# Numerators of a linear-attention layer alternating between column halves of TensorE, the state update in halves, and the products of routing logits and row places in two column halves

### What is the reference?

```python
# linear attention, chunk by chunk; S is 8x8 for each head, z has 8 numbers
A = jnp.einsum('bhid,bhjd->bhij', q, k) * mask
num = jnp.einsum('bhij,bhjd->bhid', A, v) + jnp.einsum('bhid,bhde->bhie', q, S)
den = jnp.sum(A, axis=-1) + jnp.einsum('bhid,bhd->bhi', q, z) + EPS
out = num / den[..., None]
S = S + jnp.einsum('bhjd,bhje->bhde', k, v)
z = z + jnp.sum(k, axis=2)
# routing
logits = xt @ Wg
probs = jax.nn.softmax(logits, axis=-1)
topw, topi = jax.lax.top_k(probs, TOP_K)
```

### What was edited?

- `lin_numer` goes through the eight pairs of heads and, for each, writes first to one column half (first sequence), then to the other (second sequence). The products with the state come behind both. The products and their operands are the same.
- `lin_state` computes each sequence's k'v in two halves: heads 0 to 7 against heads 0 to 7 into partitions 0 to 63, and heads 8 to 15 against heads 8 to 15 into partitions 64 to 127. The two blocks off the diagonal, which the mask set to zero, are no longer computed. There are two groups of four sequences in place of three groups; VectorE masks each in two halves of 64 partitions, and adds to the state in two halves of 64 partitions. The calls of the third group go away, in TensorE's and VectorE's lists, and the second group stands mostly where the third stood.
- `moe_route` (logits) and `place` (row places and counts) write each product in two column halves, 64 columns of weights each.

The core of the diff; other hunks move the calls of `lin_state` in the same way in the later chunks and adapt counts in waits.

```diff
@@ -46,6 +46,7 @@
 FC = FF // 128
 HV = HD + 1
 NP = H // 2
+HALF_STATE = HD * HV
 GROUPS = ((6,), (7, 8), (9, 10), (11, 12), (13, 14))
 SPARSE = [r for group in GROUPS for r in group]
 DENSE = [r for r in range(2 * NCH) if r not in SPARSE]
...
@@ -196,11 +197,11 @@
         q_bd = prod_mem[:, 0:HD * NT].rearrange("p (h t) -> p h t", h=HD)
         phi_q = prod_mem[:, HD * NT:(HD + 1) * NT]
         v_bd = sb("v_bd", [128, B, NP, 2, HV])
-        att_size, ktok_size, state_size = 2 * NP * 2 * CH, B * D, B * H * HV
+        att_size, ktok_size, state_size = 2 * NP * 2 * CH, B * D, B * HALF_STATE
         att = hist_mem[:, 0:att_size].rearrange("p (k r b i t) -> p k r b i t", k=2, r=2, b=2, i=4)
         k_tok = hist_mem[:, att_size:att_size + ktok_size].rearrange("p (b f) -> p b f", b=B)
         dstate = hist_mem[:, att_size + ktok_size:att_size + ktok_size + state_size].rearrange(
-            "p (b h e) -> p b h e", b=B, h=H)
+            "p (b h e) -> p b h e", b=B, h=HD)
         state = sb("state", [128, B, H, HV])
         den = sb("den", [128, J, H])
         rden = sb("rden", [128, J, H])
...
@@ -1801,8 +1802,9 @@
                 if split:
                     pe.wait_ge(xT_rest, n + 1)
                 for j in range(J):
-                    last = nc.tensor.matmul(bank[:, MB, E * j:E * j + E], xfT[:, 128 * j:128 * j + 128], wg[:],
-                                            start=True, stop=True)
+                    for q in range(2):
+                        last = nc.tensor.matmul(bank[64 * q:64 * q + 64, MB, E * j:E * j + E],
+                                                xfT[:, 128 * j + 64 * q:128 * j + 64 * q + 64], wg[:], start=True, stop=True)
                 last.then_inc(routed, 1)
 
             def moe_up(n, e):
...
@@ -2022,25 +2024,24 @@
                     pe.wait_ge(v_ready, 2 * (c + 1))
                     pe.wait_ge(ktok_ready, 2 * min(c + 1, NCH - 1))
                     if c:
-                        pe.wait_ge(state_ready, c)
+                        pe.wait_ge(state_ready, 2 * c)
                 if j == 1 and c:
                     routed_away(NCH + c)
                 elif j == 1:
                     pe.wait_ge(odd_scaled, EV * N1)
                 if j >= 2:
                     pe.wait_ge(lin_ready, J * c + j - 1)
-                for p in range(2):
-                    b = 2 * j + p
-                    o = bank[64 * p:64 * p + 64, numer_bank(c, j), 0:H * HV]
-                    for r in range(2):
-                        for i4 in range(4):
-                            n = 4 * r + i4
-                            last = nc.tensor.matmul(o[:, 2 * HV * n:2 * HV * n + 2 * HV], att[:, j % 2, r, p, i4],
-                                             v_bd[:, b, n].rearrange("p r e -> p (r e)"), start=(n == 0),
-                                             stop=(c == 0 and n == NP - 1), skip_group_check=True)
-                    if c:
-                        last = nc.tensor.matmul(o, phi_q[:, CH * b:CH * b + CH], state[:, b].rearrange("p h e -> p (h e)"),
-                                         start=False, stop=True, skip_group_check=True)
+                o = [bank[64 * p:64 * p + 64, numer_bank(c, j), 0:H * HV] for p in range(2)]
+                for n in range(NP):
+                    for p in range(2):
+                        last = nc.tensor.matmul(o[p][:, 2 * HV * n:2 * HV * n + 2 * HV], att[:, j % 2, n // 4, p, n % 4],
+                                                v_bd[:, 2 * j + p, n].rearrange("p r e -> p (r e)"), start=(n == 0),
+                                                stop=(c == 0 and n == NP - 1), skip_group_check=True)
+                if c:
+                    for p in range(2):
+                        b = 2 * j + p
+                        last = nc.tensor.matmul(o[p], phi_q[:, CH * b:CH * b + CH], state[:, b].rearrange("p h e -> p (h e)"),
+                                                start=False, stop=True, skip_group_check=True)
                 last.then_inc(numer, 1)
 
             def lin_state(c, k):
...
@@ -2048,11 +2049,14 @@
                 if k == 0:
                     pe.wait_ge(lin_ready, J * c + J - 1)
                 else:
-                    pe.wait_ge(state_masked, 3 * c + k)
-                for b in range(3 * k, min(3 * k + 3, B)):
-                    o = bank[:, TB, H * HV * (b % 3):H * HV * (b % 3) + H * HV]
-                    last = nc.tensor.matmul(o, k_tok[:, b], v_bd[:, b].rearrange("p n r e -> p (n r e)"),
-                                            start=True, stop=True)
+                    pe.wait_ge(state_masked, 4 * c + 2 * k)
+                for b in range(4 * k, 4 * k + 4):
+                    at = HALF_STATE * (b % 4)
+                    for r in range(2):
+                        rows = slice(64 * r, 64 * r + 64)
+                        last = nc.tensor.matmul(bank[rows, TB, at:at + HALF_STATE], k_tok[:, b, rows],
+                                                v_bd[:, b, 4 * r:4 * r + 4].rearrange("p n r e -> p (n r e)"),
+                                                start=True, stop=True)
                 last.then_inc(state_parts, 1)
 
             def lin_transpose(c):
...
@@ -2075,10 +2079,16 @@
                 k, g = SPARSE.index(r), GROUP_OF[r]
                 pe.wait_ge(selected, SELECT_OPS * (k + 1))
                 pe.wait_ge(consts, CONSTS)
-                nc.tensor.matmul(place_at, before[:], mask[:, slot(r)], start=True, stop=False, skip_group_check=True)
-                last = nc.tensor.matmul(place_at, every[:], ahead[:, slot(r), 0:J], start=False, stop=True, skip_group_check=True)
+                halves = slice(0, 64), slice(64, 128)
+                for h in halves:
+                    nc.tensor.matmul(place_at[h], before[:, h], mask[:, slot(r)], start=True, stop=False, skip_group_check=True)
+                for h in halves:
+                    last = nc.tensor.matmul(place_at[h], every[:, h], ahead[:, slot(r), 0:J], start=False, stop=True,
+                                            skip_group_check=True)
                 if r == GROUPS[g][-1]:
-                    last = nc.tensor.matmul(count_at, every[:], ahead[:, slot(r), J], start=True, stop=True, skip_group_check=True)
+                    for h in halves:
+                        last = nc.tensor.matmul(count_at[h], every[:, h], ahead[:, slot(r), J], start=True, stop=True,
+                                                skip_group_check=True)
                 last.then_inc(positioned, 1)
 
             experts = {}
...
@@ -2181,9 +2191,8 @@
             tile_turn(0)
             lin_state(0, 0)
             moe_transpose(7)
+            moe_route(7)
             lin_state(0, 1)
-            moe_route(7)
-            lin_state(0, 2)
             tile_turn(1)
             lin_values(1)
             tile_up(0)
...
@@ -2997,15 +3000,18 @@
                    ).then_inc(lin_ready, 1)
 
             def lin_state(c, k):
-                dve.wait_ge(state_parts, 3 * c + k + 1)
-                nb = min(3, B - 3 * k)
-                tt(dstate[:, 3 * k:3 * k + nb].rearrange("p b h e -> p b (h e)"),
-                   bank[:, TB, 0:nb * H * HV].rearrange("p (b f) -> p b f", b=nb),
-                   bc(state_mask[:].rearrange("p h e -> p (h e)"), 1, nb), ALU.mult).then_inc(state_masked, 1)
-                if k == 2:
-                    dve.wait_ge(state_masked, 3 * (c + 1))
+                dve.wait_ge(state_parts, 2 * c + k + 1)
+                for r in range(2):
+                    rows = slice(64 * r, 64 * r + 64)
+                    tt(dstate[rows, 4 * k:4 * k + 4].rearrange("p b h e -> p b (h e)"),
+                       bank[rows, TB, 0:4 * HALF_STATE].rearrange("p (b f) -> p b f", b=4),
+                       bc(state_mask[rows, HD * r:HD * r + HD].rearrange("p h e -> p (h e)"), 1, 4), ALU.mult).then_inc(state_masked, 1)
+                if k == 1:
                     dve.wait_ge(numer, J * (c + 1))
-                    tt(state[:], state[:], dstate, ALU.add).then_inc(state_ready, 1)
+                    for r in range(2):
+                        own = state[64 * r:64 * r + 64, :, HD * r:HD * r + HD].rearrange("p b h e -> p b (h e)")
+                        dve.wait_ge(state_masked, 4 * (c + 1) - 1 + r)
+                        tt(own, own, dstate[64 * r:64 * r + 64].rearrange("p b h e -> p b (h e)"), ALU.add).then_inc(state_ready, 1)
 
             def lin_residual(c):
                 dve.wait_ge(lin_projected, c + 1)
...
@@ -3146,13 +3152,12 @@
             lin_out(0, 3)
             lin_state(0, 0)
             lin_phi_low(1)
-            lin_state(0, 1)
             moe_rank(7)
             select(7)
             lin_phi(1)
             rows(7)
             gates(7)
-            lin_state(0, 2)
+            lin_state(0, 1)
             lin_residual(0)
             lin_xf(0)
             lin_att(1, 0)
```

(25 more changed lines are left out.)

### What does the profiler show before the change?

How to read it: one execution, slowest core, us unless ns; L and a number is a source line. 1 busy time by engine, 2 the same in 40 slices (tenths; PEclk the granted TensorE clock), 3 DMA queues, 4 the chain that set the end, 5 groups by cost and what they waited for, 6 DMA issues and landing times.

```text
span 781.0 us, 17059 instructions
## 1 busy us (share of the span) xinstructions
PE 651.1 (83%) x5202; PEld 540.2 (69%) x5202; DVE 592.3 (76%) x1684; ACT 480.9 (62%) x1270; POOL 480.8 (62%) x550
## 2 busy tenths in 40 slices
PE   4835375897998979877887999999999999979897
PEld 3514153676776868666676678878888898969786
DVE  4587989889899999989976878678776856734335
ACT  3974648789798978936475663727365364543442
POOL 2027999599798989989558416017425713371554
PEclk9967576999999999989889999999999999989999
DMA  6231130402305031130100345426353554564642
GB/s 221 71 90 36 38 88 13 125 15 57 97 1 138 13 97 41 23 115 1 56 12 14 115 120 156 133 58 181 116 153 99 155 152 127 154 183 126 167 154 78
DMA packets 106766, 73.99 MB, mean 95 GB/s; under 512 B 44992, under 2 KB 94656, under 8 KB 106432
## 3 DMA queue, kind: packets, MB, share of 16 engines
q1 hardware_dynamic: 102080, 63.58, 28.1%
q0 software_dynamic: 4608, 9.45, 4.3%
HBM read 45.47 MB, written 27.53 MB: 93 GB/s over the span
## 4 chain that ended last, share of the span: by engine, by line
PE 29%; ACT 5%; DMA 4%; SPq 4%; issue 3%; POOL 3%; DVE 3%; DVEq 0%; ACTq 0%; POOLq 0%
PE bank L2038 5%; PE bank L2124 4%; PE bank L2103 3%; PE bank L2004 3%; POOL s_xs L954 3%; ACT prod_mem L1309 2%; PE bank L2152 2%; PE bank L2054 2%; PE bank L1838 1%; PE bank L2042 1%; PE bank L1866 1%; PE bank L2094 1%; SPq L625 1%; DMA s_ys<-q_p 1%; SPq L628 1%
## 5 line engine op out<-in xcount | busy, mean ns | idle before, releaser
L1838 PE MATMUL bank<-w,hid 128*128 128x128 f32 x768 | 103.2, 292 | 24.9 <-DVE y_even L2723 12.4
L1838 PEld LDWEIGHTS bank<-w,hid 128*128 128x128 f32 x768 | 98.5, 206 | 34.9 <-issue 13.1
L886 POOL TENSOR_TENSOR oq_mem<-hist_mem,q_t 128x384 f32<-128x384 f32 (+1 forms) x96 | 101.4, 1092 | 0.0
L1177 ACT ACTIVATE hid<-bank 128x512 f32<-128x512 f32 x112 | 62.6, 595 | 33.0 <-PE bank L1818 32.3
L2124 PE MATMUL bank<-w,wv 128*128 x448 | 62.9, 284 | 4.8 <-ACT q_p L1356 3.7
L2038 PEld LDWEIGHTS bank<-v_bd,hist_mem 128*64 128x64 f32 x1024 | 59.7, 140 | 9.9 <-issue 9.1
L1747 PE MATMUL bank<-xnT_h,wtap_h 128*128 128x512 f32 x104 | 50.0, 480 | 19.2 <-DVE qkv L2545 10.3
L2591 DVE TENSOR_REDUCE hist_mem<-hist_mem 128x64 f32<-128x320 f32 x128 | 62.2, 486 | 3.4
L2124 PEld LDWEIGHTS bank<-w,wv 128*128 128x128 f32 x448 | 56.1, 196 | 9.8 <-issue 9.6
L2038 PE MATMUL bank<-v_bd,hist_mem 128*64 128x18 f32 x1024 | 62.6, 214 | 0.1
L954 POOL DMA_INDIRECT s_xs<-xf,row_at x40 | 39.6, 990 | 34.2 <-DVE row_at L3047 22.9
(11 more groups left out here) (303 smaller groups left out, 1867.8 us busy)
## 6 DMA issues: line engine op xcount, KB each, us to landing
hid<-in_w SPq DMA_DIRECT2D x72, 128.0 KB
s_qkv<-qkv SPq DMA_DIRECT2D x24, 256.0 KB, 3.4
pin<-s_xs SPq DMA_DIRECT2D x76, 64.0 KB
pin<-s_qkv SPq DMA_DIRECT2D x16, 256.0 KB, 2.8
kk<-in_w SPq DMA_DIRECT2D x30, 128.0 KB
s_ys<-q_p SPq DMA_DIRECT2D x28, 128.0 KB
s_ys<-q_t SPq DMA_DIRECT2D x28, 128.0 KB
s_xs<-zeros SPq DMA_DIRECT2D x40, 64.0 KB
```

The source lines that it names most:

```text
L886: tt(oq[:, :, j, :, 0:HD], s_at, bc(turned[:, n, j], 2, HD), ALU.mult).then_inc(o_part, 1)
L1177: nc.scalar.activation(hid[:, e % 2, f], bank[:, ZB + f, :], ACT.Relu).then_inc(hid_ready, 1)
L1838: last = nc.tensor.matmul(bank[:, y_bank(e, wide), tokens], hid[:, e % 2, f, tokens], w2[:, e, f], start=(f == 0), stop=(f == FC - 1))
```

### How fast was the old version?

| | |
|---|---|
| time, median of 3 runs | 779.74 us (778.51 to 789.27) |
| the profiled execution, its own time | 782.75 us |
| its span | 781.0 us |
| PE busy | 651.1 us (83%) |
| PEld busy | 540.2 us (69%) |
| DVE busy | 592.3 us (76%) |
| ACT busy | 480.9 us (62%) |
| POOL busy | 480.8 us (62%) |
| granted TensorE clock, mean | 0.926 of full speed |

### Did it help?

Faster: a run takes 1.0% less time than it did.

| | before | after |
|---|---|---|
| time, median of 20 runs | 779.49 us (772.98 to 789.27) | 775.25 us (764.01 to 779.92) |
| ratio, 95% interval | | 0.9896 (0.9868 to 0.9924) |
| profiled execution, its own time (span) | 782.75 us (781.0) | 766.92 us (765.2) |
| PE busy | 651.1 us | 620.9 us |

The ratio leaves out executions more than 1.5% above the fastest of their kernel. The pair of profiled executions differs by 15.8 us, twice that; it is read for where time goes and not for how much.

What follows compares the result with a forecast made beforehand. TensorE was taken as the bound of the second stage. Numerators 22 us, state about 7 and logits and places at most 2 made some 30 us gross; two thirds, 19 us, gave 761 us, range 751 to 773.

Steps and rivals of the forecast that it cites:

- The mechanism, alternating column halves: Numerator pieces: the weight load is what is paid and overlaps when halves alternate, 61 ns falling towards the value projection's 36.
- the 30 us in all: Whole kernel: numerators, state update, logits and places together save some 30 us of TensorE's time, gross.
- the premise that TensorE is the bound all through the second stage: Second stage, 430 to 690 us: TensorE is the bound, busy 29.48 of 30 us in 560 to 590 us.
- Not all reaches the end ... I take two thirds: Whole kernel: waits for masks, VectorE, scatters and tile loads absorb part of some 30 us; 19 us arrive.
- 0.7 us a step, 32 steps: Numerators and state products of each second-stage step: 0.7 us less a step, 22 us over 32 steps.
- The bound of about 2.5 us for a step: Chain of scores, mask and scores through one pair of banks: a step can't fall below about 2.5 us from 3.19.
- VectorE at 22 of 26 us per chunk: Second-stage chunks: VectorE, this busy, will with scatters and tile loads end more of TensorE's waits.
- About 7 us over 7 chunks: State update: 32 pieces at about 40 ns take 1.3 us a chunk in place of 2.5, about 7 us in all.
- Logits and places bring 2 us at most: Routing logits and row places, written in two column halves: a saving of 2 us at most.

### Why was the prediction wrong?

The forecast was 761 us, 19 us less; the change brought 7.3 us in the mean over all executions, 1.0% by the ratio. TensorE's granted clock has two levels, and each microsecond that an execution spends at the lower one ("half clock") goes with 0.355 us more of its time. At equal half clock the kernel after takes 769.9 us against 780.3, 10.4 us less; it spends 9 us more at half clock. **The main cause: of 30 us less on TensorE, about 10 shortened the kernel, and about 3 of these went with TensorE's clock. TensorE was the bound only by a margin smaller than what was taken from it.**

- **The mechanism, alternating column halves, was right.** A numerator piece takes 36 ns where it took 61, 36.6 us for 1,024 in place of 62.6. That it would cost what the value projection's pieces cost, 36 ns, held to the nanosecond, and so did the 30 us in all: PE's busy time fell from 651.1 to 620.9. Trainium skill, "TensorEngine Tiling (Array Packing)", section Key Properties, says that different tiles of the array can load weights and multiply in parallel; the trace agrees, since with all 128 rows in use the price of a piece fell by 25 ns as soon as the column half changed from piece to piece.
- **The step that failed is the premise that TensorE is the bound all through the second stage, and with it "Not all reaches the end ... I take two thirds".** The share of two thirds was a guess laid over the sum; one third arrived. TensorE's busy share of 98% in a stretch of 30 us was read as if each microsecond of it counted. Products of constants put into three chunks' attention steps measured it: in the kernel before, 11.3 us of them cost 11.1 at equal half clock, so in these steps it was so. In the kernel after, 10.4 us cost 6.2.
- **"0.7 us a step, 32 steps" was right for TensorE's work and not for the time.** A step's numerators and state products take 0.84 us less. But from a chunk's first scores to its last numerators only 1.6 to 2.5 us were saved in chunks 2 to 6, where four steps make 3.4: TensorE now stood still in front of scores and numerators, 1.4 us in chunk 4, for VectorE's masks in the main. The bound of about 2.5 us for a step, from scores and mask, was right: 2.43 us was measured. ("VectorE at 22 of 26 us per chunk" rests on no row; in the stretch that the forecast read VectorE is busy 22.31 of 30 us.)
- **"About 7 us over 7 chunks" for the state was right for TensorE, which saves 6.8 us there (the forecast's own terms, 2.5 to 1.3 us, make some 8.5), and none of it is seen in the time.** The parts between the last numerators of a chunk and the first scores of the next took as long as before, 15.4 to 27.2 us, to within half a microsecond, save one that got longer. Before and after they end with a chain of which TensorE does a small part: division and projection of the finished chunk, then VectorE with residual, statistics, state and phi, and last ScalarE's masks of the heads, 3.3 us, behind which the next scores start within 0.2 us in nearly all profiles. The state in halves alone took 789.0 us against 780.2, a ratio of 1.0065, with 20 us more at half clock, and at equal half clock no less than before (1.6 us more, give or take 1.9). Its VectorE instructions are six a chunk in place of four, together 2.1 us more work. Numerators and logits without it took 767.8 us, 5.1 below the whole change, 2.3 at equal half clock (give or take 2.5).
- **"Logits and places bring 2 us at most" was too low.** The logits alone brought 3.4 us at equal half clock and a ratio of 0.9954. They stand in each turn of the first stage too, which the forecast had left out, and the second stage began 3.2 us earlier in the profiles that have them; places were not run alone.
- **The clock was left out.** The forecast read full clock in 560 to 590 us and took it as given. With the numerators alone TensorE waited 2.26 us for a mask, then ran 17 us at half clock (mean clock 0.77 over 37.8 us), and a chunk took 37.8 us where it took 32.4; of the 9.7 us that these numerators bring at equal half clock 3.9 were left in the mean (ratio 0.9970). Idle products in four such waits cut the half clock from 132.1 to 115.6 us, with more work to do and no more time. That the waits bring it on is thereby shown for that kernel.
- **No cause found there:** the wait for the mask (with the mask in two instructions TensorE's waits for it fell from 5.6 to 1.5 us, and the time stayed to within 3.4 us) and the order of tile calls (moved, no gain at equal half clock). Cutting the loads of the tiles' first weights to a quarter is worth 2.9 us at equal half clock.
- **What stays open:** how the other 20 us divide. That the parts between are held by the chain through VectorE and ScalarE's masks is read from the profiles and not shown by a run: 6.5 us of idle work on VectorE and 6.1 us on ScalarE cost nothing, but the one stood in a wait ahead of that chain and the other behind its end. Why the state in halves alone draws 20 us more half clock, and with logits and places none, is open too.

### What carries over to other kernels?

A matmul with few moving columns pays for its weight load, and alternating the column half between neighbours hides it: look for a row of the same shape that already alternates, and take its price. But an engine busy 98% of a stretch is the bound only by the margin to the next chain. Before summing savings, find what releases the first instruction behind each stretch in which work is saved, and count the saving only up to that: here the first scores of a chunk waited a few tenths of a microsecond for ScalarE already before the change, and what was saved on TensorE in the part just ahead of them didn't arrive. Test the parts alone: here a kernel without one of them does no worse.

### What did the hardware show beyond that?

- The clock moved whole kernels by 1%: within each kernel, times and mean clock went together (correlation -0.8 for before), 0.355 us per us at half clock. Making TensorE faster opened waits, and the clock fell behind one of 2.26 us; 6.6 us of useless products in such waits took 16 us off the half clock and did not lengthen the kernel with the alternating numerators.
- The clock can outweigh the work: the state in halves alone and all but the numerators differ by the logits and places in halves, and by 13.9 us in the mean, of which 10.5 goes with the clock (29.6 us of half clock).
- A VectorE instruction on 64 partitions took as long as on 128 with the same length: 451 ns for 64x288 and 447 for 128x288.
